# Expert tiles of a two-layer network: first products from f16 parts instead of f32, and fewer additions that wait for the one before

### What does this kernel compute?

```python
weights, selected = jax.lax.top_k(x @ gate_kernel, 2)          # x: 8192 tokens x 256, f32
weights = softmax(weights)
# rows sorted by expert; w0, w1: 64 x 256 x 512, wo: 64 x 512 x 256, f32
inter = silu(ragged_dot(sorted_x, w0)) * ragged_dot(sorted_x, w1)
out = ragged_dot(inter, wo)                                    # back to token order, then
x = x + sum over the two choices of out * weights
```

### What does the change do?

The first products are made from two f16 parts of each operand (high and low), in three passes that are summed in PSUM, by the helper `product` that other stages use already. ScalarE writes the high part of the scaled weights of each tile and VectorE the low part, two instructions each of 128x1024. VectorE also writes the two parts of the turned rows. The weighing of the result (k_y) moves from VectorE to ScalarE, behind the high weights of the tile after next; the product k_it of tile i-1 moves behind the parts of tile i on VectorE. An addition waits for the one two before it, and for the one right before only where that is the last tile of an expert; a third table, made on VectorE and loaded with the other two, tells which. GpSimd reads it by a register load in each tile. TensorE reads one table in each tile instead of three.

```diff
@@ -1989,7 +1989,8 @@
 W_DMAS = 3 * 16
-NTAB = 16 * 4
+NTAB = 16 * 5
+LANDED = 16
 def load_expert(sp, g, v, u):
...
@@ -2123,6 +2127,11 @@
                 then(dve.tensor_scalar(te_i[:, :, 1], te_i[:, :, 0], QUAD - 1, None, ALU.bitwise_and))
                 then(dve.tensor_copy(end_i[:], end[:]))
+                then(dve.tensor_tensor(cmp_[:], tile_f[:].unsqueeze(2).to_broadcast([P, 2, E1]),
+                                       end[:].unsqueeze(1).to_broadcast([P, 2, E1]), ALU.is_equal))
+                then(dve.tensor_reduce(te_f[:], cmp_[:], AX.X, ALU.max))
+                then(dve.tensor_scalar(te_i[:, :, 2], te_f[:], float(LANDED), None, ALU.mult))
                 then(dve.tensor_scalar(ci[:, 0:1], end[:, E1 - 1:E1], -1.0, None, ALU.add))
                 then(dve.tensor_scalar(quads[:], ci[:, 0:1], 2, None, ALU.logical_shift_right))
...
@@ -2189,7 +2198,8 @@
         xg = [sb(f"k_xg{u}", [P, ROW1]) for u in range(R)]
         wk = [sb(f"k_wk{u}", [P, K2]) for u in range(R)]
         wr = [sb(f"k_wr{u}", [P, 1]) for u in range(R)]
-        xT = [sb(f"k_xT{u}", [P, DC, P]) for u in range(2)]
+        xT = [[sb(f"k_xT{u}{p}", [P, DC, P], F16) for p in ("h", "l")] for u in range(2)]
+        w16 = [[sb(f"k_w16_{u}{p}", [P, 2, DC, MLP], F16) for p in ("h", "l")] for u in range(2)]
         sl = sb("k_sl", [P, MLP])
         it = [sb(f"k_it{u}", [P, MLP]) for u in range(2)]
         iT = sb("k_iT", [P, MC, P])
...
@@ -2234,29 +2253,38 @@
                         out=xg[u][:], out_offset=None, in_=g.xn3,
                         in_offset=bass.IndirectOffsetOnAxis(ap=si[u][:], axis=0)).then_inc(x_in[u], 16)
-                def add(q, u):
-                    wait_alone(pool, g, put[u], q * 16)
+                def add(q, u, plain=False):
+                    wait_alone(pool, g, put[u], q * LANDED)
                     pool.tensor_copy(di[u][:], g.row_dst[:, q, u:u + 1]).then_inc(di_ok, 1)
                     wait_alone(pool, g, di_ok, q * R + u + 1)
                     wait_alone(pool, g, y_ok, q * R + u + 1)
-                    if u >= 1:
-                        wait_alone(pool, g, put[u - 1], q * 16 + 16)
-                    else:
-                        wait_alone(pool, g, put[R - 1], q * 16)
+                    two_back = q * LANDED + (LANDED if u >= 2 else 0)
+                    one_back = q * LANDED + (LANDED if u >= 1 else 0)
+                    if not isinstance(q, int) or q * R + u >= 2:
+                        wait_alone(pool, g, put[(u + 2) % R], two_back)
+                    if not plain:
+                        other_expert = of_tile(pool, 2, q, u)
+                        wait_alone(pool, g, put[(u + 3) % R], one_back - LANDED + other_expert)
+                    elif not isinstance(q, int) or q * R + u >= 1:
+                        wait_alone(pool, g, put[(u + 3) % R], one_back)
                     add_rows(pool, g, y[u], di[u], put[u])
                 m = last_quad(pool)
                 for u in range(R):
                     gather(0, u)
-                with pool.Fori(1, m + 1) as q:
+                for q in (1, 2):
+                    for u in range(R):
+                        add(q - 1, u, plain=q * R + u <= 2 * R)
+                        gather(q, u)
+                with pool.Fori(3, m + 1) as q:
                     for u in range(R):
                         add(q - 1, u)
                         gather(q, u)
                 for u in range(R):
-                    add(m, u)
+                    add(m, u, plain=u == 0)
                 for u in range(R):
-                    wait_alone(pool, g, put[u], m * 16 + 16)
+                    wait_alone(pool, g, put[u], m * LANDED + LANDED)
             @block.tensor
             def _(pe):
...
@@ -2282,28 +2310,21 @@
                         last = pe.transpose(ip[:, k, :], it[u % 2][:, P * k:P * k + P], g.ident[:])
                     last.then_inc(ip_ok, 1)
-                def first_products(q, u, e, place):
+                def first_products(q, u):
                     i = q * R + u
-                    pe.wait_ge(xT_ok, i + 1)
-                    pe.wait_ge(w_in, e * W_DMAS + W_DMAS)
+                    pe.wait_ge(xT_ok, i * 2 + 2)
+                    pe.wait_ge(w_lo, i * 2 + 2)
                     for m in range(2):
                         for k in range(DC):
-                            last = pe.matmul(h[u % 2][:, m, :], xT[u % 2][:, k, :], w01[:, place, m, k, :],
-                                             start=(k == 0), stop=(k == DC - 1))
+                            last = product(pe, h[u % 2][:, m, :], [x[:, k, :] for x in xT[u % 2]],
+                                           [w[:, m, k, :] for w in w16[u % 2]], k == 0, k == DC - 1)
                     last.then_inc(h_ok, 1)
-                def expert_of(q, u):
-                    at = te[:].rearrange("o s (q u) -> o s q u", u=R)
-                    return (pe.value_load(at[:, 0, q, u:u + 1], min_val=0, max_val=E1 - 1),
-                            pe.value_load(at[:, 1, q, u:u + 1], min_val=0, max_val=R - 1))
                 def place_before(q, u, back):
-                    at = te[:].rearrange("o s (q u) -> o s q u", u=R)
                     q, u = (q, u - back) if u >= back else (q - 1, u - back + R)
-                    return pe.value_load(at[:, 1, q, u:u + 1], min_val=0, max_val=R - 1)
+                    return of_tile(pe, 1, q, u)
                 def tile(q, u, first=False):
-                    e, place = expert_of(q, u)
                     if not first or u >= 2:
                         before = place_before(q, u, 2)
                     x_by_column(q, u)
...
@@ -2325,52 +2346,85 @@
             def _(act):
                 m = last_quad(act)
-                def by_column(i):
-                    act.wait_ge(ip_ok, i)
+                def high_weights(q, u):
+                    e, place = of_tile(act, 0, q, u), of_tile(act, 1, q, u)
+                    act.wait_ge(w_in, e * W_DMAS + W_DMAS)
+                    for n in range(2):
+                        act.mul(w16[u % 2][0][:, n, :, :].rearrange("p c n -> p (c n)"),
+                                w01[:, place, n, :, :].rearrange("p c n -> p (c n)"), WS).then_inc(w_hi, 1)
+                def y_out(q, u):
+                    i = q * R + u
+                    act.wait_ge(yp_ok, i + 1)
+                    act.wait_ge(wr_ok, i + 1)
+                    act.wait_ge(put[u], q * LANDED)
+                    act.mul(y[u][:], yp[u % 2][:], wr[u][:, 0:1]).then_inc(y_ok, 1)
+                def by_column(q, u):
+                    act.wait_ge(ip_ok, q * R + u + 1)
                     act.copy(iT[:].rearrange("p a b -> p (a b)"), ip[:].rearrange("p a b -> p (a b)")).then_inc(iT_ok, 1)
                 def tile(q, u, first=False):
                     i = q * R + u
-                    if not first or u >= 1:
-                        by_column(i)
                     act.wait_ge(h_ok, i + 1)
                     act.wait_ge(it_ok, i)
-                    act.activation(sl[:], h[u % 2][:, 0, :], ACT.Silu).then_inc(sl_ok, 1)
+                    act.activation(sl[:], h[u % 2][:, 0, :], ACT.Silu, scale=1.0 / WS).then_inc(sl_ok, 1)
+                    high_weights(*ahead(q, u))
+                    if not first or u >= 1:
+                        y_out(*((q, u - 1) if u else (q - 1, R - 1)))
+                    by_column(q, u)
+                for u in range(2):
+                    high_weights(0, u)
                 for u in range(R):
-                    tile(0, u, True)
+                    tile(0, u, first=True)
                 with act.Fori(1, m + 1) as q:
                     for u in range(R):
                         tile(q, u)
-                by_column(m * R + R)
+                y_out(m, R - 1)
             @block.vector
             def _(dve):
                 m = last_quad(dve)
-                def y_out(q, u):
-                    dve.wait_ge(yp_ok, q * R + u + 1)
-                    dve.wait_ge(put[u], q * 16)
-                    dve.tensor_scalar(y[u][:], yp[u % 2][:], wr[u][:, 0:1], None, ALU.mult).then_inc(y_ok, 1)
+                def low_weights(q, u):
+                    place = of_tile(dve, 1, q, u)
+                    for n in range(2):
+                        dve.wait_ge(w_hi, q * (2 * R) + 2 * u + n + 1)
+                        dve.scalar_tensor_tensor(
+                            out=w16[u % 2][1][:, n, :, :].rearrange("p c n -> p (c n)"),
+                            in0=w01[:, place, n, :, :].rearrange("p c n -> p (c n)"), scalar=WS,
+                            in1=w16[u % 2][0][:, n, :, :].rearrange("p c n -> p (c n)"),
+                            op0=ALU.mult, op1=ALU.subtract).then_inc(w_lo, 1)
+                def product_of(q, u):
+                    i = q * R + u
+                    dve.wait_ge(sl_ok, i + 1)
+                    dve.wait_ge(ip_ok, max(i - 1, 0) if isinstance(i, int) else i - 1)
```

(56 more changed lines are left out.)

### What does the profiler show before the change?

The page is one execution under the profiler, slowest core; times in us unless marked ns, Lnnn a source line. Parts: engine busy times, 40 slices in busy tenths (PEclk is TensorE's granted clock), DMA queues, the critical chain, the costliest instruction groups (busy, mean ns, idle before and its releaser), DMA issues. The chain is left out here.

```text
span 4246.1 us, 56597 instructions
## 1 busy us (share of the span) xinstructions
PE 3411.3 (80%) x16875; PEld 2038.3 (48%) x16876; DVE 2215.5 (52%) x4674; ACT 1188.1 (28%) x2091; POOL 1208.5 (28%) x1244
## 2 busy tenths in 40 slices
PE   2777777775886776888699968788854999999998
PEld 1111111114665664555466646566643666666565
DVE  2777777784544345577565545555555222222222
ACT  2111111102332223333255533332415221222121
POOL 2111111102333312223245420100100455555554
PEclk7555555557998767989799979999966999999999
DMA  4433232222111642111234311101120555555553
GB/s 92 82 62 83 58 78 55 52 24 62 41 43 60 202 159 81 59 45 60 69 95 113 68 40 47 43 30 40 40 65 20 141 146 130 157 129 145 154 148 92
DMA packets 291828, 351.55 MB, mean 83 GB/s; under 512 B 47434, under 2 KB 226700, under 8 KB 290700
## 3 DMA queue, kind: packets, MB, share of 16 engines
q1 hardware_dynamic: 149900, 191.02, 13.7%
q10 hardware_dynamic: 94208, 99.43, 10.2%
q0 software_dynamic: 47616, 59.84, 8.2%
HBM read 235.72 MB, written 118.59 MB: 83 GB/s over the span
## 5 line engine op out<-in xcount | busy, mean ns | idle before, releaser
L418 DVE TENSOR_REDUCE b_m<-b_sc 128x2 f32<-128x1024 f32 x512 | 612.2, 1219 | 255.3 <-PE b_sc L291 252.4
L291 PE MATMUL b_sc<-b_ks,b_qs 48*128 48x512 f16 x1024 | 495.7, 589 | 240.7 <-DMA b_ks<-k 135.1
L2291 PE MATMUL k_h<-k_w,k_xT 128*128 x1280 | 578.5, 595 | 0.7 <-DVE k_xT L2358 0.7
L2366 DVE TENSOR_TENSOR k_it<-k_h,k_sl 128x512 f32<-128x512 f32 x160 | 110.7, 692 | 628.0 <-ACT k_sl L2338 628.0
L291 PEld LDWEIGHTS b_sc<-b_ks,b_qs 48*128 48x128 f16 x1024 | 68.9, 107 | 617.3 <-DVE b_m L418 425.4
L2378 POOL DMA_INDIRECT out_dram<-k_y,k_di x160 | 256.2, 1601 | 341.4 <-DMA out_dram<-k_y,k_di 166.6
L2291 PEld LDWEIGHTS k_h<-k_w,k_xT 128*128 128x128 f32 x1280 | 231.7, 191 | 232.4 <-issue 232.3
L2276 PE MATMUL k_yp<-k_wo,k_iT 128*128 x1280 | 303.6, 380 | 0.9 <-ACT k_iT L2330 0.9
L2276 PEld LDWEIGHTS k_yp<-k_wo,k_iT 128*128 128x128 f32 x1280 | 230.7, 190 | 26.8 <-issue 1.6
L42 PE MATMUL s_yp<-s_w2s,s_hs 128*128 128x256 f16 x1536 | 202.2, 293 | 40.8 <-ACT s_hs L1125 26.4
L2338 ACT ACTIVATE k_sl<-k_h 128x512 f32<-128x512 f32 x160 | 95.7, 598 | 463.7 <-PE k_h L2291 463.7
(11 more groups left out here) (354 smaller groups left out, 6006.6 us busy)
## 6 DMA issues: line engine op xcount, KB each, us to landing
k_w<-in_L_ffn_w_dram SPq DMA_DIRECT2D x128, 512.0 KB, 4.6
k_wo<-in_L_ffn_wo_dram SPq DMA_DIRECT2D x64, 512.0 KB, 5.9
g_w<-in_L_ffn_W_dram SPq DMA_DIRECT2D x16, 1024.0 KB, 7.2
b_qs<-q ACTq DMA_DIRECT2D x24, 512.0 KB, 13.5
a_xt<-in_L_attn_x_dram SPq DMA_DIRECT2D x8, 1024.0 KB, 6.9
xs<-a_xs ACTq DMA_DIRECT2D x16, 512.0 KB, 4.0
q_rows<-a_qrow ACTq DMA_DIRECT2D x8, 1024.0 KB, 6.7
q<-a_q ACTq DMA_DIRECT2D x16, 512.0 KB, 6.7
```

Source lines behind the costliest of these rows:

```text
L291: last = pe.matmul(sc[t % 2][:, j, :], qs[ub][:, h0 + j, P * c:P * c + P], ks[ub][:, h0 + j, :], start=True, stop=True)
L418: dve.tensor_reduce(m[ub][:, c, h0:h0 + HG], sc[t % 2][:], AX.X, ALU.max).then_inc(m_ok, 1)
L2291: last = pe.matmul(h[u % 2][:, m, :], xT[u % 2][:, k, :], w01[:, place, m, k, :], start=(k == 0), stop=(k == DC - 1))
L2366: dve.tensor_tensor(it[u % 2][:], h[u % 2][:, 1, :], sl[:], ALU.mult).then_inc(it_ok, 1)
```

### How fast was the old version?

| what | value |
|---|---|
| time, median of 3 | 4256.34 us (4253.37 to 4271.0) |
| profiled execution, span | 4246.1 us |
| busy in the whole span | PE 3411.3, DVE 2215.5, ACT 1188.1, POOL 1208.5 us |
| busy from 3600 to 3700 us | PE 99.37, DVE 27.88, ACT 20.11, POOL 52.07 us |
| the same stretch, granted TensorE clock, DMA share | 1.00, 0.55 |
| additions (POOL out_dram) that waited for an addition to land | 56, 166.6 us in all |
| turns of rows (PEld k_xp) that waited for the gather | 31, 30.2 us in all |

### Faster or slower?

New time over old: 1.0453, so slower.

The changed kernel takes 4454.7 us (median of 4 runs, 4430.37 to 4462.67) against 4258.77 us for the kernel before. The ratio is 1.0453, 95% interval 1.0418 to 1.0488: slower by 4.5%, where a gain of 2% was forecast.

A forecast was written before the change was run, and what follows sets the result against it. TensorE paced the expert tiles at 5.82 us; its step would fall to 5.06, taken as 5.3 because GpSimd's loop may bind. 0.52 x 160 = 83 us less, plus a few at the start, gave 4172 us, between 4115 and 4250.

The forecast's parts named there:

- GpSimd's loop: Expert tiles, addition and gather feeding two steps ahead: fits 5.06 us with a 3.5 us landing, about 5.6 with a slow one.
- The shorter product: First product on TensorE: 12 f16 matmuls at 0.223 us, 2.68 us instead of 3.44, step falling to about 5.06 us.
- The late k_y: Strongest slow case: k_y behind ScalarE's high weights delays addition and gather, 6.0 us a step, about 4285 us; slower given 0.11.
- the forecast's ceiling of 122 us: Most the shorter first product could save over the 160 expert tiles, with TensorE's step at about 5.06 us.
- Relief from the relaxed wait: Additions' landing of 5.73 us leaves GpSimd's loop for 96 of 160 tiles, those not following a change of expert; 64 still wait.
- VectorE and ScalarE "below 5.06 us, neither should bind": Expert tiles: VectorE about 4.1 us a tile, ScalarE about 4, both under TensorE's step, though VectorE's slack is thin.

### Why was the prediction wrong?

**The main cause.** GpSimd's loop of one addition and one gather a tile came to set the pace of the expert tiles, and the change lengthened it. Before, GpSimd's own work from one addition to the next was about 4.95 us (2.64 to the gather, 1.01 for its issue, 0.20 for the copy of row numbers, 1.1 to the next addition) and hid under TensorE's 5.82 us. The read of the table, 0.6 us, and the second wait beside it raise it to 5.84 us, as the kernel before shows that was given the new additions alone; TensorE needs 5.04 us after the change. The mean step went from 5.91 to 7.09 us. Taken apart in the trace over 148 steps (5.92 to 7.15 us in the mean), about 0.5 us of that is the longer way to the addition, with the spared waits for landings already taken off; 0.36 us is GpSimd instructions held up while VectorE made low weights; and 0.37 us is longer waits for k_y. Taking the read alone out of the changed kernel brings 4454.7 down to 4360.04 us, 2.1 of the 4.5 points. The new additions alone make the kernel before slower, 1.0075.

**The shorter product: right.** The forecast took 12 f16 matmuls at 0.223 us, 2.68 us in place of 3.44, and a step of 5.06 us on TensorE. They took 2.59 us, and the step was 5.04 us in stretches where nothing else held it. With the read, the late k_y, nearly all of the weight splitting and most of the weights' loads taken away the kernel ran in 4141.63 us, 0.9757 of before: 106 us less than the kernel before beside it (4247.37 us), near the forecast's ceiling of 122 us. (The kernel before with its loads cut was not run; its mean step of 5.91 against 5.82 us leaves it at most some 15 us to gain.) With the loads at full size no kernel run here was faster than before.

**GpSimd's loop: the step that failed.** The forecast named the loop from addition to gather, rows, last product, k_y and the next addition but one. It found that this fits in 5.06 us with a landing of 3.5 us, needs 5.6 us with a slow one, and took 5.3 us a step. Two things were off. First, it took about 1 us from the end of k_y to the addition. The register load of the table stands just there and was given no price: the trace shows 1.8 us at least after the change, 1.0 before, and 2.4 in the median, 1.3 before. Second, GpSimd's own issue time of 4.95 us was never set against the new step of 5.06: that leaves 0.1 us of slack, too little to make up for a landing that meets a load of weights (6 to 6.5 us in place of 3.3 to 3.9). Before, the slack was 0.9 us a tile, and the same late landings cost 0.1 us a step (5.91 in the mean against 5.82). With the read, the late k_y and nearly all of the splitting gone the step was still 6.14 us in the mean at a median of 5.15, 1.0075 in time, and cutting the weights' loads to a sixteenth of their bytes made it 5.21 us: that is where the gain of the products would have gone even without the read.

**TensorE's clock: no term in the forecast.** When rows came late TensorE stood still, and it then ran at a lower granted clock. In the kernel just named, after 4.16 us without a matmul, it was granted 0.57 over 4 us, between its two levels of 1.2 and 2.4 GHz, and a last product took 3.45 us in place of 1.73. In the changed kernel 40 of 160 last products took over 2.6 us, none before, 57 us in all above the usual time. How much of these 57 us the time of the kernel felt is open: no run changed the clock and left the late rows.

**Relief from the relaxed wait: wrong in sign once the read is counted.** The forecast counted 96 of 160 additions freed as "a real relief". The waits for a landed addition did fall, from 166.6 us to some 8 us in all. But an addition lands 3.9 us after its issue in the median, and GpSimd came to the next one after 4.95 us anyway. So a typical landing was covered by GpSimd's own work, and sparing the late ones was worth less than the read.

**The late k_y: right in kind, its size not shown.** The forecast's way to the slow side was k_y held up behind the high weights, 6.0 us a step. Additions did wait longer for k_y, 0.97 us a step in the mean where it was 0.60 before. With k_y put ahead of the high weights the changed kernel took 4421.81 us, 0.6 points less. But the low weights then fell on other GpSimd instructions, and the hold-ups rose from about 58 to about 108 us, so the price of the late k_y is not that number.

**VectorE and ScalarE "below 5.06 us, neither should bind": true of their sums, wrong in effect.** VectorE's instructions took the 1.22 us forecast, but while one ran, a GpSimd copy of 0.20 us took up to 1.28. Over the stage such hold-ups came to about 58 us. With the low weights cut to 16 columns the copies were back at 0.20 us in the median and the kernel took 4403.05 us, 1 point less. The Trainium skill, "SBUF — State Buffer", section "Who interferes with whom", says that a VectorE instruction with two inputs in SBUF contends with a GpSimd instruction that reads SBUF, and that the port pair they share is an exclusive lock; by that rule a low weight (two SBUF inputs) holds up a copy, and the trace agrees: one copy that began 0.05 us after a low weight took 1.22 us.

### What carries over to other kernels?

Before a bottleneck engine is shortened, add up the loop of the next engine as its program runs it, issue, register loads and waits included, and compare its slack with the transfers that come late now and then: here the slack absorbed them before the change. A wait that can be skipped by a condition has to be worth more than the reading of the condition. Here the read cost 0.6 us on every tile, and a typical wait that it spared was covered by other work of the same engine. An edit that moves one instruction can move what collides with it: before its gain is read as the price of the move, look whether the collisions stayed the same.

### What did the runs show of the hardware?

- A register load from a small table in SBUF takes about 0.6 us of GpSimd's time (0.29 and 0.16 us are its two longest pieces), and the same pieces, 0.28 and 0.15 us, come twice on ScalarE where it reads two.
- An indirect gather or addition of 128 rows lands 3.3 to 3.9 us after its issue in the median in the changed kernel; in the cases shown, while 1.5 MB of weights were on their way, it took 6.3 to 6.5 us. With the weights' loads cut to a sixteenth, no addition took over 4 us.
- While VectorE made a low weight (128x1024, two inputs in SBUF, 1.22 us), a GpSimd copy of 0.20 us took up to 1.28 us, and with k_y early the issue of an addition took 1.96 us in the median in place of 1.60.
- A gap of 4.16 us in TensorE's work was followed by a stretch at a granted clock of 0.57, in a stage where a kernel without such gaps held 1.00 throughout.
